# The eight sums of a turn behind its first matrix sub-batch, in a four-layer graph network

### Which function is being tuned?

```python
h = jnp.maximum(_layernorm(x), 0.0)
# layer 0
msg = h[src] @ W_msg + b_msg
agg = jax.ops.segment_sum(msg, dst, num_segments=x.shape[0])
...
# layer 1
m = m + mask[:, None] * (h @ w_r)          # one of 16 relations for each edge
out = jax.ops.segment_sum(m, dst, num_segments=feat.shape[0])
...
# layer 2, three hops with the same matrix
msgs = edge_vals[:, None] * x[src]
emb = jax.ops.segment_sum(msgs, dst, num_segments=x.shape[0])
```

### What does the change do?

In a turn of a message pass VectorE now does the first matrix sub-batch, then the 8 sums, then the other sub-batches and the record work. Before, all sub-batches and the record work stood ahead of the sums. The instructions, their data and their waits are the same. A turn without sub-batches is the same as before. The order on all other engines is the same too.

```diff
                         if not (isinstance(g, int) and g == NG - 1):
                             one_hot(n, g + 1, (r + 1) % 2)
-                        for c, pos, h in parts[r]:
+                        for c, pos, h in parts[r][:1]:
+                            matrix_part(c, h, pos)
+                        accumulate(n, i, r, acc)
+                        for c, pos, h in parts[r][1:]:
                             matrix_part(c, h, pos)
                         ahead = next_chunk(parts[r], 3)
...
                         ahead = next_chunk(parts[r], 12)
                         if ahead:
                             record_weights(*ahead)
-                        accumulate(n, i, r, acc)
```

### What does the profiler show before the change?

How to read it: one execution, slowest core, us unless ns; L and a number is a source line. 1 busy time by engine, 2 the same in 40 slices (tenths; PEclk the granted TensorE clock), 3 DMA queues, 4 the chain that set the end, 5 groups by cost and what they waited for, 6 DMA issues and landing times.

```text
span 8102.8 us, 137853 instructions
## 1 busy us (share of the span) xinstructions
PE 5763.9 (71%) x42888; PEld 4300.4 (53%) x42889; DVE 4742.2 (59%) x10501; ACT 1520.3 (19%) x4267; POOL 4829.4 (60%) x5107
## 2 busy tenths in 40 slices
PE   3676766666756666666764877777777777787777
PEld 3666666666636666566664322222265555555555
DVE  5787888888848778888885000000055555555555
ACT  2111111111131111111110000000033333333333
POOL 1777777777627777777775111111037777777776
PEclk6656666666666655666565999999956666666666
DMA  6444454554544544545543999999923333232332
GB/s 194 79 83 82 81 82 82 82 83 79 88 153 82 84 81 81 83 79 83 82 81 94 424 426 415 426 414 426 416 64 81 82 82 82 81 82 81 83 81 68
DMA packets 795036, 1177.50 MB, mean 145 GB/s; under 512 B 617421, under 2 KB 645486, under 8 KB 766912
## 3 DMA queue, kind: packets, MB, share of 16 engines
q1 hardware_dynamic: 624379, 931.36, 37.4%
q0 software_dynamic: 164496, 230.86, 14.4%
q10 hardware_dynamic: 5684, 9.22, 0.4%
HBM read 919.30 MB, written 258.34 MB: 145 GB/s over the span
## 4 chain that ended last, share of the span: by engine, by line
POOL 39%; DMA 20%; issue 19%; PE 15%; DVE 5%; ACT 1%; DVEq 1%; POOLq 0%; SPq 0%; ACTq 0%
POOL arena L538 24%; POOL arena L570 15%; DMA arena<-B_d 13%; DMA arena<-tab,idx 6%; PE ps L985 5%; PE ps L1038 4%; PE ps L967 2%; DVE ps L1397 1%; DVE arena L1400 1%; DMA tab<-arena 1%; DVE arena L1398 1%; PE ps L1077 1%; PE ps L1092 0%; DVE pair L1361 0%; PE ps L1127 0%
## 5 line engine op out<-in xcount | busy, mean ns | idle before, releaser
L538 POOL DMA_INDIRECT arena<-tab,idx x3232 | 3058.0, 946 | 1167.8 <-issue 1118.3
L570 POOL DMA_INDIRECT arena<-tab,idx x1664 | 1581.7, 951 | 659.9 <-issue 621.4
L985 PE MATMUL ps<-arena 128*128 x6656 | 1356.4, 389 | 864.0 <-DMA arena<-tab,idx 796.9
L985 PEld LDWEIGHTS ps<-arena 128*128 128x128 f32 x6656 | 1294.3, 298 | 938.4 <-issue 937.6
L967 PE MATMUL ps<-arena 128*64 128x98 f32 x15872 | 1344.6, 346 | 466.0 <-DVE arena L1400 460.6
L967 PEld LDWEIGHTS ps<-arena 128*64 128x64 f32 x15872 | 1138.1, 204 | 619.0 <-DVE arena L1400 559.2
L1038 PE MATMUL ps<-arena,ev 128*64 128x512 f32 (+1 forms) x4836 | 1104.4, 603 | 349.4 <-DMA arena<-B_d 278.7
L1038 PEld LDWEIGHTS ps<-arena,ev 128*64 128x64 f32 x4836 | 391.7, 143 | 1061.9 <-issue 719.4
L1398 DVE TENSOR_TENSOR arena<-arena,ps 128x784 f32<-128x784 f32 x992 | 953.9, 962 | 0.0
L1397 DVE TENSOR_TENSOR ps<-arena,ps 128x512 f32<-128x512 f32 x992 | 682.9, 688 | 433.2 <-PE ps L967 432.9
L561 POOL DMA_INDIRECT ev<-emb_d,dvI x186 | 175.8, 945 | 1254.7 <-PE ps L1038 1032.6
(11 more groups left out here) (248 smaller groups left out, 4158.3 us busy)
## 6 DMA issues: line engine op xcount, KB each, us to landing
arena<-B_d SPq DMA_DIRECT2D x186, 3136.0 KB, 24.8
B_d<-arena SPq DMA_DIRECT2D x248, 784.0 KB
arena<-tab,idx POOLq DMA_INDIRECT x4896
arena<-rel_d SPq DMA_DIRECT2D x208, 256.0 KB, 3.3
tab<-arena SPq DMA_DIRECT2D x26, 1024.0 KB, 3.9
arena<-rec_d SPq DMA_DIRECT2D x63, 257.5 KB
attr_s<-arena SPq DMA_DIRECT2D x13, 512.0 KB, 3.2
arena<-attr_s SPq DMA_DIRECT2D x208, 32.0 KB
```

Source lines behind the costliest of these rows:

```text
L538: pool.indirect_dma_start(ring[:, at:at + D], None, table, bass.IndirectOffsetOnAxis(ap=idx[:, k % R, u:u + 1], axis=0)).then_inc(gather_o ...
L570: pool.indirect_dma_start(gat[:, r, k * 2 * D:(k + 1) * 2 * D], None, tab3, bass.IndirectOffsetOnAxis(ap=idx[:, r, k:k + 1], axis=0)).then ...
L985: ins = pe.matmul(ps[6 + r % 2][:, k * D:(k + 1) * D], S[:, r % 2, k, :], ring[:, bass.ds(at[k], D)], start=True, stop=True)
```

### How fast was the old version?

| what | value |
|---|---|
| median of three runs | 8099.64 us |
| profiled execution, its own time | 8104.67 us |
| its span | 8102.8 us |
| mean granted TensorE clock | 0.674 |
| busy PE / DVE / ACT / POOL | 5763.9 / 4742.2 / 1520.3 / 4829.4 us |
| L538, gathers of both passes, POOL | 3232 of 946 ns, 24% of the chain that ended last |
| L1347, the 8 one-hots of a turn, DVE | 1215 ns |
| L1397, L1398, L1400, one sub-batch, DVE | 688, 962, 681 ns |
| L1361, one sum, DVE | 219 ns |
| L985, one record of the products, PE | 389 ns, 16 in a turn |
| L967, one record of a sub-batch, PE | 346 ns, 16 in a sub-batch |

### What was predicted before the run?

GpSimd's gathers were taken to bound both passes at 10.0 us a turn, with the new loop averaging the same. 8100 + 28 for late gathers and slow stretches + 8 for four-sub-batch turns gave about 8136 us, range 8096 to 8215.

### Did it help?

The kernel now needs 2.6% more time.

The changed kernel took 8309.3 us (median of 4 runs, 8297.99 to 8311.93) against 8100.16 us for the kernel before beside it, a ratio of 1.0256 with a 95% interval of 1.0244 to 1.0269. That is 209 us more. Its profiled execution had a span of 8296.2 us and a mean granted TensorE clock of 0.640, before 0.674.

What follows compares the result with a forecast made beforehand.

Steps and rivals of the forecast that it cites:

- The direction: Whole kernel: slower by over 0.2% at chance 0.60, within 0.2% at 0.36, faster by over 0.2% at 0.04.
- the loop: In both passes: products, sums, later sub-batches, TensorE's last sub-batch, next products; claimed to become as long as GpSimd's turn, 10.0 us.
- late gathers and slow stretches: In both passes: delays that can no longer be caught up, put at 0.07 us a turn, 28 us.
- That GpSimd bounds the passes before: Both passes go at GpSimd's pace: 320 gathers of a 400 us stretch, 10.0 us a turn.
- The length of the loop at the lower clock: 11.1 us with three sub-batches, 9.0 with two, 10.05 on average; about 10.5 with 0.5 for record work and semaphore steps.
- The average of the loop: In both passes, over both clocks: 1 / (0.78/10.5 + 0.22/8.5) = 10.0 us a turn.
- an excess of 0.07 us a turn: In both passes: cost of late gathers and slow stretches over some 400 turns, 28 us.
- the share of full clock: TensorE in the passes: a granted clock of 0.61 read as full speed for some 22% of the time.
- the faster turns of 8.5 us: Turns at full clock: products take 1.99 us and VectorE's own work bounds the turn at about 8.5 us.
- The way to the other side: Full-clock stretches refill GpSimd's lead wholly, the loop stays hidden, time stays at 8102 us; within 0.2% had chance 0.36.
- The eight turns of four sub-batches: At the end of pass 0: each grows by about 1 us, 8 us in all.
- GpSimd's lead of three turns: In the passes: claimed to even out a part of the swings, not all.

### Why was the prediction wrong?

The prediction was 8136 us, 36 us above the kernel before; measured were 209 us, outside the range. The direction and the loop were right. But the loop was forecast to be as long as GpSimd's turn on average, so that only late gathers and slow stretches would cost something. It is longer and sets the pace of both passes.

**The main cause.** VectorE's sums of a turn wait for that turn's products. Behind the first sub-batch, they hold up the second and third, TensorE's last sub-batch and its next products. This closed loop needs about 10.5 us a turn, and GpSimd's gathers, which set the pace before, need 10.0. Two runs show that it needs both the wait and what stands behind it: with the sums of the previous turn in the same place the kernel took 8088.2 us against 8088.9 before; with the turn's own sums behind the second sub-batch it took 8090.8 us, although VectorE waited 492 us for products there.

**That GpSimd bounds the passes before: right.** It made 8 gathers in 10.0 us in every long stretch. In the changed kernel it does not bound them: with seven gathers a turn instead of eight the kernel still took 8283.9 us, 2.4% above the kernel before.

**The length of the loop at the lower clock, forecast as 11.1 and 9.0 us for three and two sub-batches and 10.5 us on average with record work: the parts nearly right, the average 0.3 us too short.** The medians of turns at 1.2 GHz without record work, and with a short load of TensorE's slot registers, are 11.28 and 9.20 us (distance from products to products in the trace, 100 and 75 turns). Record work adds 0.46 us to one turn and 1.87 us to another in every 6.4, which is 0.36 us a turn. The forecast had no term for that load (TensorE reads from it where the turn's eight gathered tiles lie). It takes 0.59 us in the median and lies hidden behind the last sub-batch, but in about every eighth turn it took 1.2 to 1.9 us, as it did in 59 turns of the kernel before. Such turns with two sub-batches took 10.32 us in the median (41 turns) where 9.20 is usual; spread over eight turns that is 0.14 us. Two rows show one of them, in which the load took 1.86 us, with 0.82 us of issue ahead of the products:

```profile
3083.08 1.57 PE L967 MATMUL ps<-arena 128*64 128x98 f32 x16 [2.18 <-DVE arena L1400]
3085.47 3.67 PE L985 MATMUL ps<-arena 128*128 x16 [0.82 <-issue]
```

Over all 334 turns of two or three sub-batches whose products ran slowly (3.2 us or more) the mean is 10.8 us. The 50 such turns with fast products took 8.7 us on average, where 8.5 was forecast.

**The average of the loop, put at 10.0 us with an excess of 0.07 us a turn: wrong, and this is the step that failed.** It rested on the share of full clock, taken over as 22% from the trace before. In the stretches from 400 to 2000 and from 2700 to 4200 us full clock, 2.4 GHz, was granted for 21 to 22% of the time before and for 7 to 8% after (granted clock 0.61 and 0.54). I had used that share to let the faster turns of 8.5 us even out the slow ones. The same sum with the measured 10.8 and 8.7 us is an estimate: 1 / (0.78/10.8 + 0.22/8.7) is 10.3 us, and 1 / (0.925/10.8 + 0.075/8.7), with a share of 7.5%, is 10.6 us. Measured were 10.54 and 10.48. So by this estimate the slow turns' extra length and the lower share have about an equal part in the excess, which was 0.5 us and not 0.07, over 384 turns 196 us instead of 28. The 0.07 itself came from no row. The way to the other side, in which stretches at full clock refill GpSimd's lead, failed with it.

**The eight turns of four sub-batches, forecast as 8 us: right**, 8 us from the distances in the trace.

**GpSimd's lead of three turns** was no help once the average of the loop lay above 10.0 us. Up to 800 us GpSimd still made 159 to 161 gathers in 200 us in the changed kernel; in the next two stretches of 200 us it made 151 and 147. The lead was used up, and from there on GpSimd went at the pace of the loop.

| what was run | ratio to the kernel before | us a turn, 400 to 2000 and 2700 to 4200 us | excess over 10.0 us x 384 turns, plus 8 us | measured excess |
|---|---|---|---|---|
| the change | 1.0256 | 10.54, 10.48 | 204 us | 209 us |
| the change, with seven of eight multiplications of each first sub-batch left out on TensorE (off the loop) | 1.0237 | 10.50, 10.41 | 183 us | 189 us |
| the change, with GpSimd's eighth gather of each turn left out | 1.0243 | 10.59, 10.52 | 221 us | 195 us |
| the change, with seven of eight multiplications of each last sub-batch left out (in the loop) | 1.0154 | 10.28, 10.31 | 121 us | 122 us |
| sums of the previous turn in that place | 0.9999 | 10.0, 10.0 | none | none |
| own sums behind the second sub-batch | 1.0000 | 10.0, 10.0 | none | none |

With seven gathers the sum comes out 26 us too high. The first twenty turns of its two passes took 10.3 and 10.1 us each, less than the stretches from which the sum is made.

### To carry to other kernels

On an engine that works in order, an instruction that waits for another engine passes its wait on to everything behind it. Ahead of moving it forward, write down the loop that its wait closes (its producer, itself, what now stands behind it, and the producer's next start), and compare its length with the pace of the engine that sets it; a margin of 20% idle time on the moved engine says nothing about that. If work must be taken earlier, take that of the turn before, whose producer has ended; here that cost nothing (8088.2 us against 8088.9). Do not carry a share of TensorE's full clock over from one order of work to another: price the loop at the lower clock first. And price it by the mean of its turns: here a long register load in every eighth turn, which a median doesn't show, was about a quarter of the excess.

### What was not expected of the hardware?

Less work on TensorE did not bring a higher clock. In these kernels the share of full clock went with how long TensorE worked without a pause. The table has the unbroken stretches of TensorE in the timeline (pauses under 0.35 us not counted; the ninth decile, the length that one stretch in ten exceeds, in pass 1, for the kernel before in both passes) and the share of full clock in the stretches from 400 to 2000 and from 2700 to 4200 us:

| kernel | unbroken stretch, ninth decile | full clock |
|---|---|---|
| before | 8.2 and 8.5 us | 21 to 22% |
| sums of the previous turn there | 8.5 us | 21 to 22% |
| own sums behind the second sub-batch | 8.4 us | 23 to 24% |
| the change | 7.1 us | 7 to 8% |
| the change with seven gathers a turn | 7.1 us | 6 to 7% |
| less work in the first sub-batch | 6.1 us | 3 to 5% |
| less work in the last sub-batch | 5.2 us | under 1% |

Before, TensorE waits up to some 8 us for a late gather and then makes up for it with little pause; in the changed kernel it has a pause of 1.9 us or more ahead of a sub-batch in each of the 392 turns. There the products ran clearly faster (under 3.2 us instead of 3.68) in 52 of these turns, where it was 113 before, and in 36 of the 52 they stood directly behind the record's eight matmul records, with no pause between. Three rows of the changed kernel's timeline:

```profile
3054.80 1.57 PE L967 MATMUL ps<-arena 128*64 128x98 f32 x16 [0.51 <-DVE arena L1400]
3056.31 2.08 PE L958 MATMUL ps<-arena 128*128 128x128 f32 x8
3058.18 2.38 PE L985 MATMUL ps<-arena 128*128 x16
```

This is a pattern over seven kernels and not an experiment on the clock; an unbroken stretch is also shorter in time when its matmuls run faster. No run here held the loop and changed only the pauses, so how much of the 209 us a kept clock would have saved is an estimate from the sum above (10.3 us a turn instead of 10.6), and stays open. The Trainium skill, page "TensorE: Matmul & The Clock Gate", section "What's actually happening", says that the lower level is the default and that activity lifts it. The rows agree with that order: the four kernels with the shortest unbroken stretches have the least full clock, down to under 1% at 5.2 us.

The other surprise is TensorE's own register load. In the changed kernel it was mostly hidden: of 339 turns with a load of 1.2 us or less, 331 have a pause under 0.35 us ahead of their products. Of the 53 turns with a longer load, 51 have a longer pause, most of them 0.7 to 1.4 us. When seven of eight multiplications of each last sub-batch were left out, so that 0.59 us stood ahead of the products instead of 1.57, all 268 turns without record work had a pause over 0.35 us there, 0.69 us in the median. What makes the load longer in about every eighth turn stays open.
